# The convolution's matrices loaded once, and one image's addition issued a pair later

### What does this kernel compute?

```
x = x + gamma * batchnorm(leaky(lam * einsum('bchw,ckh->bckw', ln_c(x), P))) + beta   # statistics over all 256 images
t = tokens(x)                                     # (b, 1024, 128)
logits = ln_t(t) @ gate_w.T + gate_b              # 64 experts
topv, topi = top_k(softmax(logits over tokens), 8)     # per image and expert
pooled = sum over k of ln_t(t)[topi] * topv
out_e = (gelu([pooled, 1] @ weight1) , 1) @ weight2    # per expert
t = t + scatter_add(out_e * topv at topi)
```

### What does the change do?

`conv_p` is loaded into partitions 0 to 31 alone. `pw` is cleared by a POOL memset at the start, and its four blocks are written one by one: VectorE writes blocks 0 and 2, ScalarE blocks 1 and 3, each from the same 32 partitions, scaled by `lam_col`. `lam` has a semaphore of its own, and the wait for the other constants moves to the batch norm. In the second phase POOL's step becomes: the second image's addition of pair p + 2, the first image's addition of pair p + 3, rstd, rstd.

```diff
-            for w in range(WQ):
-                sp.dma_start(p_raw[S * w:S * w + S, :], conv_p).then_inc(p_here, 16)
+            sp.dma_start(p_raw[0:S, :], conv_p).then_inc(p_here, 16)
...
-                    pe.wait_ge(pw_done, 2)
+                    pe.wait_ge(pw_done, WQ)
...
-                    act.wait_ge(p_here, 16 * WQ)
-                    act.wait_ge(lam_done, 1 + WQ)
-                    act.activation(pw[:, :, 1, :], p_raw.rearrange("p (c m) -> p c m", c=P), ACT.Identity,
-                                   scale=lam_of[:, 1:2]).then_inc(pw_done, 1)
+                    act.wait_ge(p_here, 16)
+                    act.wait_ge(lam_here, 16)
+                    act.wait_ge(pw_zero, 1)
+                    for w in (1, 3):
+                        act.activation(pw[S * w:S * w + S, :, 1, :], p_raw[0:S, :].rearrange("p (c m) -> p c m", c=P),
+                                       ACT.Identity, scale=lam_col[0:S, :]).then_inc(pw_done, 1)
...
-                    dve.wait_ge(p_here, 16 * WQ)
-                    dve.wait_ge(const_here, 16 * 5)
-                    for w in range(WQ):
-                        rows = slice(S * w, S * w + S)
-                        dve.tensor_copy(lam_of[rows, w % 2:w % 2 + 1], lam_col[rows, :]).then_inc(lam_done, 1)
-                    dve.wait_ge(lam_done, 1 + WQ)
-                    dve.tensor_scalar(pw[:, :, 0, :], p_raw.rearrange("p (c m) -> p c m", c=P), lam_of[:, 0:1], None,
-                                      ALU.mult).then_inc(pw_done, 1)
+                    dve.wait_ge(p_here, 16)
+                    dve.wait_ge(lam_here, 16)
+                    dve.wait_ge(pw_zero, 1)
+                    for w in (0, 2):
+                        dve.tensor_scalar(pw[S * w:S * w + S, :, 0, :], p_raw[0:S, :].rearrange("p (c m) -> p c m", c=P),
+                                          lam_col[0:S, :], None, ALU.mult).then_inc(pw_done, 1)
...
+            dve.wait_ge(const_here, 16 * 4)
             dve.wait_ge(bn_sum, 1)
...
         def _(pool):
+            pool.memset(pw_flat, 0.0).then_inc(pw_zero, 1)
             pool.memset(ident[:, :], 0.0).then_inc(ident_done, 1)
...
                     pool.tensor_tensor(here, ex, here, ALU.subtract).then_inc(m_ready, 1)
+                if 0 <= p + 2 < NP:
+                    add(p + 2, 1)
                 if first:
                     add(p + 3, 0)
                 if early:
                     rstd(p + 1, 0)
-                if first:
-                    add(p + 3, 1)
-                if early:
                     rstd(p + 1, 1)
```

More of the change, by code:

```diff
@@ L194, in metaformer_program @@
         lam_col = sb("lam_col", [P, 1])
-        lam_of = sb("lam_of", [P, 2])
         g_one = sb("g_one", [P, 2])
@@ L312, in metaformer_program @@
         const_here = sem("const_here")
-        lam_done = sem("lam_done")
+        lam_here = sem("lam_here")
+        pw_zero = sem("pw_zero")
         pw_done = sem("pw_done")
@@ L417, in wait_home @@
             if u == GPC:
-                wait_for(eng, pw_done, 2)
+                wait_for(eng, pw_done, WQ)
             wait_for(eng, z_ready, GROUPS * (u // GPC - 1))
@@ L432, in _ @@
         def _(sp):
-            sp.dma_start(lam_col[:, :], lam.rearrange("(a n) -> a n", a=1).to_broadcast((P, 1))).then_inc(const_here, 16)
+            sp.dma_start(lam_col[:, :], lam.rearrange("(a n) -> a n", a=1).to_broadcast((P, 1))).then_inc(lam_here, 16)
             def tiles(n, count):
@@ L941, in _ @@
                 dve.memset(j_count[S * j:S * j + S, j:j + 1], COUNT / TOTAL).then_inc(masks_done, 1)
-            dve.memset(lam_of[:, :], 0.0).then_inc(lam_done, 1)
-            dve.wait_ge(lam_done, 1)
             dve.memset(eps_col[:, :], EPS_C).then_inc(eps_done, 1)
```

### What did one profiled run look like?

How to read it: one execution, slowest core, us unless ns; L and a number is a source line. 1 busy time by engine, 2 the same in 40 slices (tenths; PEclk the granted TensorE clock), 3 DMA queues, 4 the chain that set the end, 5 groups by cost and what they waited for, 6 DMA issues and landing times.

```text
span 1073.9 us, 37437 instructions; the slowest of 8 cores (1051.8 to 1073.9 us)
## 1 busy us (share of the span) xinstructions
PE 610.8 (57%) x14241; PEld 499.5 (47%) x14241; DVE 869.9 (81%) x1995; ACT 745.2 (69%) x1437; POOL 721.1 (67%) x1632
## 2 busy tenths in 40 slices
PE   0045544554655555655645656726788886766374
PEld 0035543554544544544644544626777773433221
DVE  5789999999999999999999999887899871111085
ACT  2669999899999999999999999525667642100010
POOL 3968898898999899998899898126788861000000
PEclk9996686776675767765676755557899998998698
DMA  9967765755754745745744741027788745999999
GB/s 286 262 191 219 223 193 185 243 174 190 264 182 175 271 182 189 270 177 176 271 183 175 262 193 44 4 44 141 151 169 169 166 117 196 296 342 328 301 316 371
DMA packets 57215, 222.68 MB, mean 207 GB/s; under 512 B 4236, under 2 KB 8204, under 8 KB 52812
## 3 DMA queue, kind: packets, MB, share of 16 engines
q1 hardware_dynamic: 45292, 185.67, 50.6%
q0 software_dynamic: 4608, 16.78, 9.3%
q10 hardware_dynamic: 7136, 17.83, 4.6%
HBM read 195.10 MB, written 25.03 MB: 205 GB/s over the span
## 4 chain that ended last, share of the span: by engine, by line
DVE 28%; DMA 21%; PE 15%; ACT 13%; issue 11%; POOL 8%; ACTq 1%; DVEq 1%; SPq 0%; POOLq 0%
DVE arena_s L969 14%; DMA arena_g<-rest_tiles 10%; DVE arena_s L1003 7%; ACT arena_g L811 6%; DMA arena_w<-weight 5%; PE ps L572 3%; DMA arena_w<-rest_tiles 3%; ACT pooled L786 2%; POOL arena_g L1188 2%; POOL arena_w L1242 2%; PE ps L755 2%; ACT arena_w L786 2%; DMA arena_g<-own_tiles 2%; PE ps L667 2%; DVE arena_s L1000 2%
## 5 line engine op out<-in xcount | busy, mean ns | idle before, releaser
L586 PE MATMUL ps<-arena_g,arena_w 64*64 64x128 f32 x5376 | 246.6, 352 | 211.6 <-ACT arena_w L786 80.6
L586 PEld LDWEIGHTS ps<-arena_g,arena_w 64*64 64x64 f32 x5376 | 227.7, 181 | 233.4 <-issue 233.3
L1188 POOL TENSOR_SCALAR arena_g<-arena_w,arena_s 128x128 f32<-128x128 f32 x568 | 245.5, 455 | 4.4 <-POOL arena_s L1180 4.4
L1188 POOL TENSOR_SCALAR arena_g<-arena_g,arena_s 128x128 f32<-128x128 f32 x564 | 243.7, 457 | 0.5 <-POOL arena_s L1180 0.5
L811 ACT ACTIVATE arena_g<-arena_w,arena_s 128x128 f32<-128x128 f32 x448 | 180.9, 489 | 18.1 <-POOL arena_s L1180 18.1
L969 DVE BATCH_NORM_STATS2 arena_s<-arena_g 128x6 f32<-128x256 f32 x512 | 169.9, 409 | 18.6 <-DMA arena_g<-rest_tiles 15.4
L811 ACT ACTIVATE arena_g<-arena_g,arena_s 128x128 f32<-128x128 f32 x438 | 176.6, 487 | 6.5 <-POOL arena_s L1180 6.5
L969 DVE BATCH_NORM_STATS2 arena_s<-arena_w 128x6 f32<-128x256 f32 x512 | 169.9, 410 | 11.1 <-DMA arena_w<-rest_tiles 11.1
L572 PE MATMUL ps<-arena_g,arena_w 32*32 32x128 f32 x5632 | 115.4, 370 | 83.9 <-ACT pooled L786 54.1
L572 PEld LDWEIGHTS ps<-arena_g,arena_w 32*32 32x32 f32 x5632 | 89.0, 124 | 107.0 <-issue 99.4
L1003 DVE BATCH_NORM_STATS2 arena_s<-arena_w 128x6 f32<-128x512 f32 x224 | 136.2, 671 | 2.8 <-ACT arena_w L786 2.8
(11 more groups left out here) (149 smaller groups left out, 1031.1 us busy)
## 6 DMA issues: line engine op xcount, KB each, us to landing
arena_g<-rest_tiles SPq DMA_DIRECT2D x28, 2048.0 KB, 14.2
arena_w<-rest_tiles SPq DMA_DIRECT2D x27, 2048.0 KB, 9.4
arena_w<-weight SPq DMA_DIRECT2D x32, 1024.0 KB, 12.4
arena_g<-own_x POOLq DMA_DIRECT2D x31, 512.0 KB, 6.0
out<-arena_g ACTq DMA_DIRECT2D x31, 512.0 KB, 9.3
arena_w<-own_tiles SPq DMA_DIRECT2D x4, 2048.0 KB, 8.8
arena_g<-own_tiles SPq DMA_DIRECT2D x4, 2048.0 KB, 12.2
m_scratch<-arena_w SPq DMA_DIRECT2D x14, 512.0 KB, 2.8
```

Source lines behind the costliest of these rows:

```text
L586: last = pe.matmul(half[2 * S * c:2 * S * c + 2 * S, at:at + 2 * COLS - 1:2], both[rows, j * QUADS + q, :], z[g % 2][rows, :, :, (4 * q + ...
L1188: last = pool.tensor_scalar(home(n)[:, k, :, :], raw(n)[:, k, :, :], r[:, s:s + 1], nmr[:, s:s + 1], ALU.mult, ALU.add)
```

### What were the times without the change?

| | |
|---|---|
| time, median of 3 runs | 1074.37 us (1072.61 to 1076.6) |
| profiled execution | 1075.49 us, its span 1073.9 us (core 5) |
| spans of the 8 cores | 1051.8 to 1073.9 us |
| busy, share of the span | DVE 81%, ACT 69%, POOL 67%, PE 57% |
| chain that ended last, by engine | DVE 28%, DMA 21%, PE 15%, ACT 13%, issue 11%, POOL 8% |
| POOL's roots (L1242) | x32, mean 1663 ns, 2% of the chain |
| POOL's issues of the addition (L1249) | x31, mean 921 ns; 6.0 us to landing |
| loads of `rest_tiles` | 2048 KB each |

### Faster or slower?

Faster: a run takes 1.0% less time than it did.

The changed kernel takes 1063.13 us (median of 4 runs, 1059.35 to 1069.61) against 1075.36 us for the kernel before (4 runs): ratio 0.9897, 95% interval 0.9866 to 0.9928. A ratio is not exactly the quotient of the two medians, which is 0.9886 here. The profiled execution took 1059.35 us, its span 1057.2 us (core 3).

The account below looks back on a forecast made before the run. Transfers were taken to bound start-up, and a cycle of PE, VectorE and POOL the pairs. Independent gains sum: 1074.4 - 4.5 - 5.5, about 1064.5 us, range 1057.5 to 1070.5.

Parts of the forecast that it names:

- 4.5 us at the start: Start-up: 1,536 KB fewer in the queue land the second chunk's tiles about 5.2 us earlier; statistics end 4.5 us earlier.
- 5.5 us in the pairs: Second phase: POOL's addition issued ahead of both roots, counted as 0.4 us over 13 to 16 pairs, 5.5 us gained.
- That the limit then passes from the transfers to VectorE: Start-up: the end of the statistics, near 56.9 instead of 61.4 us, is set by VectorE and no longer by DMA.
- That the gain reaches the end: After start-up: all later loads are released relative to this work, so the 4.5 us should reach the kernel's end.
- The wait of 0.81 us that the forecast read: Pairs: VectorE waits 0.81 us for the second root, with POOL's 0.93 us addition issued between statistics and root.
- 0.9 us earlier: Pairs: with the addition issued ahead of both roots, the second root starts up to 0.9 us earlier.
- another wait, of some pairs: Pairs: in some, other waits (ScalarE's scaled image, the MATCH_REPLACE) end last, so only 0.4 us is counted.
- Most of a pair, over 10 us, against 6.0 us to land: Pairs: the delayed addition still has over 10 us before it is needed, against 6.0 us to land.
- The rival named in the forecast: Pairs: postponed addition late for PE's transposes, 1 us each or 16 us, ending near 1080 us; slower by over 0.5%: 0.05.

### Why was the prediction right, and where its steps were off?

The forecast was 1064.5 us, from 1074.4 less 4.5 us at the start and 5.5 us in the pairs; 1063.13 us was measured, 12.2 us under the 1075.36 us of the same runs.

The main cause is two gains that do not touch each other. Without the three extra copies of the matrices, 1,536 KB, the first convolution started 3.8 us earlier. With POOL's issue of an addition out from between the second image's statistics and its root, the pairs took 4.6 us less, 139.7 instead of 144.3. The drain behind the pairs, which the forecast did not have, gave 3.3 us more. With the matrices' part alone the kernel took 0.9953 of the time before (about 5 us less), with POOL's new order alone 0.9932 (about 7 us less); the product is 0.9885, and both together measured 0.9897. That the sum came within 1.4 us is partly luck: the two terms of the forecast, 10.0 us, measured 8.4, and the drain made up for it.

**The start: 1,536 KB fewer ahead of the second chunk's tiles; forecast 4.5 us, and right in its mechanism.** Mean over the cores, the first convolution started at 64.2 us before and at 60.4 us after, 3.8 us earlier. Over all the kernels profiled, those that load the matrices four times start it at 64.2, 65.4 and 65.6 us, those that load them once at 60.4 to 60.9. The runs at 65.4 and 65.6 us and two at 60.9 are of one chip, and there the difference is 4.6 us, the forecast's size. The kernel at 65.6 us was the test: it was the changed kernel with the three copies loaded again, read by nobody. VectorE's scaling started as early as in the changed kernel, and the waits for tiles, 3.43 and 1.78 us, were back. That the limit then passes from the transfers to VectorE was also as forecast: no wait for a tile is left between its scaling of the matrices and the end of the statistics, on any of the eight cores.

**That the gain reaches the end: right, to about a microsecond or two.** With the matrices' part alone the kernel took about 5 us less, between 3.3 and 6.8 by its interval. From the first convolution to the first scaling of the logits the eight kernels take 660 to 664 us whatever their start, and the experts and the output 156 to 158.

**Two side effects at the start that the forecast did not have.** Both fell into idle time on the cores shown. POOL's 14 normalisations beside VectorE's 4.85 us of scaling took 10.29 us instead of 6.04, so they lost about 4 us; POOL had waited 9.17 us for the next root's input before, and waits 2.52 now. And the second chunk's late tiles come later, since their load waits for both of ScalarE's passes (over at 51.3 instead of 48.4 us): VectorE waits 3.23 us for them, where before it waited 2.84 us for ScalarE's first eviction a little later.

**The pairs: the addition's issue between the second statistics and the second root; forecast 0.4 us a pair over 13 to 16 pairs, 5.5 us.** The place is right and the size nearly so: a steady pair went from 9.47 to 9.14 us, 0.33 us, and the stage from 144.3 to 139.7 us. On the mean over the cores, the first three of its 15 steps gave 1.0 us of this and the other twelve 3.7. In the first three TensorE's granted clock (the share of 2.4 GHz that it was given) was partly down on the slowest core of the kernel before (0.51 from 745.5 to 748 us, eight transposes in 1.94 instead of 1.06 us), so not all of that is the order's. The wait of 0.81 us that the forecast read is of such a step, which took 10.7 us; in a steady one VectorE waited 0.27 us for the root. Nor could the second root start 0.9 us earlier: it went from 0.82 to 0.52 us behind its statistics. What sets the 9.14 us now is VectorE: in a steady pair it runs from one scaling to the next without a wait, and over the 50 us from 750 us on it is busy for 48.3.

The forecast took the 0.93 us of the issue for the cost and ScalarE's scaled image for another wait, of some pairs. In the kernel before they were one thing: the second issue started 0.54 us behind ScalarE's scaling of its image (791.85 and 792.39 us in a steady pair) although POOL was free at 791.96, ended at 793.32, 0.43 us behind the statistics, and the root followed. By these figures an issue started when POOL was free would have ended with the statistics and cost next to nothing; that is an estimate, and no run had the kernel before with only that wait gone. The nearest put the addition back between the roots with its image long scaled. Where its 0.9 us of issue ended 0.4 us behind the statistics, the undisturbed pair took 9.45 us again; where it ended before them, the root came 0.51 or 0.52 us behind the statistics, as in the changed kernel.

With the addition in the same step behind both roots the pairs took 139.5 us and the kernel 1059.57 us, ratio 0.987. So the postponing by a pair is one of two ways to get it out of there, and needed for neither. Being neighbours is not enough, though: with both additions ahead of both roots and not postponed, the roots waited for ScalarE's second image, the pairs took 179.4 us and the kernel 1106.79 us; part of that is a granted clock of 0.57 for a while in some pairs.

**"Most of a pair, over 10 us, against 6.0 us to land": the step that was off.** In a steady pair the postponed addition is issued at 785.82 and TensorE's transposes want it at 794.81, 9.0 us later. Two additions issued back to back also land later, at the median 7.9 us after their issue instead of 6.0; the postponed one is the first of the two and took 6.4 to 8.0 us. The slack is 1.0 to 2.6 us and not over 4. The rival named in the forecast, additions that land late at 1 us each, is thus real and near: in the kernel that issued the postponed addition between the roots, 3.8 us later in the pair, TensorE waited for it 6 to 11 us in all on each core, the pairs took 150.9 us, and the kernel 1079.31 us, close to the 1080 us that the rival was given. In the changed kernel it did not come about: a core has one such wait at most, of 0.9 us at most.

**A term that was missing: the drain from the last scaling of the logits to the first expert's Gelu, 26.6 to 23.3 us.** From VectorE's last scaling of the masks to the first expert's Gelu, all eight cores of the kernel before took 13.5 to 13.6 us; in the changed kernel five took 10.0 to 10.2, two 11.8 and one 13.2. The same matmuls ran at another granted clock. TensorE's timeline of the last pooling and the first expert, before (core 5) and changed (core 3):

```profile
895.69 3.63 PE L667 MATMUL ps<-arena_w 128*64 128x128 f32 x32 [1.65 <-DVE arena_w L1111]
902.90 1.94 PE L705 MATMUL ps<-arena_w,ident 128*32 128x512 f32 x8 [0.94 <-ACT pooled L875]
```

```profile
878.99 1.97 PE L666 MATMUL ps<-arena_w 128*64 128x128 f32 x32 [1.65 <-DVE arena_w L1108]
884.25 1.06 PE L704 MATMUL ps<-arena_w,ident 128*32 128x512 f32 x8 [0.94 <-ACT pooled L876]
```

The windows of the pooling have the granted clock in the column after POOL's:

```profile
895.00:899.00 4.00, 3.31 (x32) 3.30 (x32) 0.44 (x1) 0.00 (x0) 0.00 (x0) 0.59 0.09 37
```

```profile
878.00:881.00 3.00, 2.01 (x33) 1.87 (x33) 0.74 (x1) 0.29 (x1) 0.00 (x0) 1.00 0.73 251
```

Near 0.5 is the level of 1.2 GHz, 1.00 that of 2.4 GHz; before, TensorE had stood idle for 3.2 us of the 4.3 from 891.4 to 895.7 us ahead of the slow pooling. In the changed kernel the pooling one pair earlier was the slow one, 3.62 us, and the last one was not. How much of this belongs to the order is open. This stretch's mean is 13.5 and 12.9 us in the two kernels with the old order, and 10.9, 12.5, 11.6 and 10.8 us in the four whose roots are neighbours and whose additions land in time: about 1.8 us less on average, with single cores anywhere between 10 and 13.5. Three of these kernels were profiled on one chip, 12.9 us with the old order against 12.5 and 11.6 us, so part of the difference can also be the chips'. Why the clock falls there less often was not tried.

### What carries over to other kernels?

Find what an engine with an in-order list does between the last input of a critical step and that step, and what that work itself waits for (here ScalarE's image, which made a short issue end late), and move it out; then check both what the moved work waits for in its new place and who waits for its result, since here the place ahead of both roots cost 40 us where the image was not ready, and the place between them 11 us where the result came late. Bytes that a start-up load need not bring are worth their transfer time as long as the first waits are for transfers behind them in the queue, and the gain ends where the next engine becomes the limit. When a phase repeats, judge a change on its steady period (9.47 to 9.14 us) and on the mean of all cores: the slowest core alone here moves by several us from run to run.

### What did the runs show of the hardware?

VectorE's scaling of 32 partitions x 4,096 floats takes as long as that of 128 partitions: 4.85 us for two against 2.35 us for one; ScalarE 7.44 us for two against 3.71 us. While VectorE does it POOL gets next to nothing done: a POOL addition of 128x32 that takes 0.25 us elsewhere took 2.27 us beside VectorE's 2.35 us of scaling in the kernel before:

```profile
44.92 2.27 POOL L1177 TENSOR_TENSOR arena_s<-arena_s 128x32 f32<-128x32 f32 x1
```

The Trainium skill, page "SBUF — State Buffer", section "SBUF: two separate sides", says that VectorE (in its two-port modes) and GpSimd share a pair of ports that is an exclusive lock for a whole instruction and not a split of bandwidth. The traces agree: in the changed kernel two normalisations of POOL that run beside the 4.85 us of scaling take 2.48 us each instead of 0.45, 4.1 us lost, and in the kernel before 2.0 us were lost beside 2.35.

POOL clears 128 x 8,192 floats in 6.92 us. An issue of an accumulating transfer holds POOL for 0.92 us, and where it waited for ScalarE it began about 0.54 us after ScalarE's end. The Trainium skill, page "DMA: Bandwidth & Descriptors", section "SWDGE vs HWDGE vs iDMA", says that accumulating during a DMA is possible only from GpSimd; no run here tried another queue.
